# A hybrid block kernel: the first FFN undivided by the second batch, its third weight quantised by VectorE, and the value product ahead of the fourth weighing

**Profiler page.** One profiled execution on the slowest core, in us unless ns is written; L12 is line 12 of the kernel. 1 busy time (PEld: TensorE's weight loads), 2 busy tenths in 40 slices (PEclk: granted clock), 3 DMA queues, 4 the chain that ended last, 5 costly groups with the idle time before them and its releaser, 6 DMA issues.

```text
span 435.2 us, 8785 instructions
## 1 busy us (share of the span) xinstructions
PE 384.7 (88%) x3202; PEld 287.6 (66%) x3202; DVE 353.2 (81%) x683; ACT 174.9 (40%) x290; POOL 201.6 (46%) x260
## 2 busy tenths in 40 slices
PE   5866887598999999999999999999999879879887
PEld 2345565365876786778776887588767667556475
DVE  7896698958987898898889898889887964885745
ACT  3852141162338231843165224813391225403413
POOL 5338217146416741566338432855174413721613
PEclk9999999999999999999999999999999998988989
DMA  6800092058006310461019100930064002700000
GB/s 218 289 2 0 26 123 27 25 73 99 2 2 88 61 50 0 65 85 48 0 34 113 48 0 2 120 50 2 2 87 71 17 2 44 106 26 2 2 26 25
DMA packets 23091, 22.39 MB, mean 51 GB/s; under 512 B 2963, under 2 KB 22547, under 8 KB 23059
## 3 DMA queue, kind: packets, MB, share of 16 engines
q1 hardware_dynamic: 23062, 21.99, 29.0%
HBM read 7.08 MB, written 2.10 MB: 21 GB/s over the span
## 4 chain that ended last, share of the span: by engine, by line
PE 48%; DVE 23%; POOL 13%; ACT 7%; issue 6%; DMA 1%; SPq 1%; DVEq 0%; POOLq 0%; ACTq 0%
PE ffn_ps L1210 12%; PE ffn_side L1224 10%; PE att_ps L1234 7%; POOL pexp L435 6%; ACT pexp L575 4%; PE att_ps L1241 3%; POOL hid_lo L408 3%; PE att_side L1326 3%; DVE h L741 3%; DVE stats L730 3%; POOL rstd L392 2%; PE ffn_side L1173 2%; PE att_side L1313 2%; DVE nmax L845 2%; DVE hid L795 2%
## 5 line engine op out<-in xcount | busy, mean ns | idle before, releaser
L408 POOL TENSOR_TENSOR hid_lo<-hid,hid_hi 128x512 f16<-128x512 f32 x63 | 74.0, 1180 | 76.4 <-ACT hid_hi L548 64.2
L543 ACT ACTIVATE th<-ffn_ps,k_tanh 128x512 f32<-128x512 f32 x64 | 44.3, 693 | 87.6 <-PE ffn_ps L1210 64.9
L435 POOL TENSOR_SCALAR_AFFINE_SELECT pexp<-pexp 128x512 f32<-128x512 f32 x64 | 53.3, 859 | 24.1 <-ACT pexp L575 24.1
L790 DVE SCALAR_TENSOR_TENSOR up<-th,ffn_ps 128x512 f32<-128x512 f32 x64 | 43.4, 678 | 24.5 <-ACT th L543 19.7
L1224 PE MATMUL ffn_side<-wd_q,hid_hi 128*128 128x256 f16 x240 | 54.4, 274 | 5.8 <-POOL hid_lo L408 5.7
L389 POOL TENSOR_SCALAR vs<-mv 128x2 f32<-128x2 f32 x32 | 6.5, 202 | 104.8 <-DVE mv L735 101.7
L1224 PE MATMUL ffn_side<-wd_q,hid_lo 128*128 128x256 f16 x240 | 54.2, 273 | 0.0
L575 ACT ACTIVATE pexp<-att_ps 128x1024 f32<-128x1024 f32 x64 | 48.8, 825 | 4.7 <-PE att_ps L1290 4.7
L795 DVE SCALAR_TENSOR_TENSOR hid<-up,ffn_ps 128x512 f32<-128x512 f32 x64 | 43.8, 684 | 8.3 <-PE ffn_ps L1210 4.5
L548 ACT CAST hid_hi<-hid 128x512 f16<-128x512 f32 x60 | 37.5, 624 | 29.2 <-DVE hid L795 23.5
L845 DVE TENSOR_REDUCE nmax<-att_ps 128x4 f32<-128x1024 f32 x32 | 38.8, 1214 | 0.3 <-PE att_ps L1258 0.2
(11 more groups left out here) (206 smaller groups left out, 872.4 us busy)
## 6 DMA issues: line engine op xcount, KB each, us to landing
w_f<-parts SPq DMA_DIRECT2D x48, 128.0 KB, 4.7
q_even<-parts SPq DMA_DIRECT2D x24, 128.0 KB, 3.9
k_even<-parts SPq DMA_DIRECT2D x24, 128.0 KB, 5.3
xin<-in_x SPq DMA_DIRECT2D x8, 256.0 KB, 2.9
out<-x SPq DMA_DIRECT2D x7, 256.0 KB, 2.2
w_f<-in_w_up SPq DMA_DIRECT2D x1, 1024.0 KB, 8.4
w_f<-in_w_gate SPq DMA_DIRECT2D x1, 1024.0 KB, 10.5
w_f<-in_w_down SPq DMA_DIRECT2D x1, 1024.0 KB, 13.1
```

The lines of the kernel that those rows point to most:

```text
L408: g.tensor_tensor(hid_lo[:, 2 * u:2 * u + 2], hid[:, u % 2], hid_hi[:, 2 * u:2 * u + 2], ALU.subtract).then_inc(s_hlo[f], 1)
L435: g.affine_select(out=blocks, in_=blocks, compare_op=ALU.is_ge, fill=0.0, base=0, pattern=[[0, HG], [1, P]], channel_multiplier=-1).then_i ...
L543: a.activation(th[:, u % 2], ffn_ps[2 * u % 3][:, :], ACT.Tanh, scale=k_tanh[:, 0:1]).then_inc(s_th[f], 1)
L790: v.scalar_tensor_tensor(up1[:, u % 2], th[:, u % 2], 1.0, ffn_ps[k % 3][:, :], ALU.add, ALU.mult).then_inc(s_up1[f], 1)
```

**Old kernel.**

| what | before |
|---|---|
| median of 3 runs | 434.53 us (431.8 to 439.5) |
| profiled execution, its own time | 436.92 us |
| profiled execution, span | 435.2 us |
| mean granted TensorE clock | 0.984 of full speed |
| TensorE (PE) busy | 384.7 us, 88% |
| VectorE (DVE) busy | 353.2 us, 81% |
| GpSimd (POOL) busy | 201.6 us, 46% |
| ScalarE (ACT) busy | 174.9 us, 40% |
| chain that ended last, by engine | PE 48%, DVE 23%, POOL 13%, ACT 7%, issue 6% |

**Task.**

```python
def ternary_quant(w):
    scale = jnp.mean(jnp.abs(w)) + EPS
    return jnp.clip(jnp.round(w / scale), -1.0, 1.0) * scale

x = x + recurrence(layernorm(x))   # maps into 32 complex states, a scan over time, maps out, D * x
x = x + ffn(layernorm(x))          # ternary: (silu(x Wu) * (x Wg)) Wd, 256 -> 1024 -> 256
x = x + attention(layernorm(x))    # 16 heads of 16, causal softmax
x = x + ffn(layernorm(x))
```

**Change tried.** In the first trip all eight up and gate blocks of batch 0 and its down product run without batch 1's transposes and input map between them; these, and batch 1's recurrence on VectorE, come after the down product. GpSimd's `quantise_down` is gone: VectorE quantises all four quarters of the third weight, and the quantisations of all three weights are interleaved anew with the hidden products. ScalarE makes the third weight's signs later. Batch 1's recurrence is split around the norm of batch 0 that feeds the attention, and the order of `low` and the second `first_parts` is exchanged. The dummy products (`stay_busy`) of the first trip are fewer. In `trip`, which runs for batches 1 to 6, `project_v(b + 1)` and its wait for the exponentials stand ahead of `weigh_v(b, 3)`.

```diff
@@ -298,7 +296,7 @@
                         sp.dma_start(rows, src).then_inc(s_st, 16)
 
             def first_stacks():
-                sp.wait_ge(s_down_q, 2)
+                sp.wait_ge(s_quant[2], NE // 2)
                 for m in range(2):
                     for a in range(3):
                         sp.wait_ge(s_first, m * 4 + (1, 3, 4)[a])
@@ -407,15 +405,6 @@
                 pool.wait_ge(s_hhi[f], q * (NE // 2) + u + 1)
                 g.tensor_tensor(hid_lo[:, 2 * u:2 * u + 2], hid[:, u % 2], hid_hi[:, 2 * u:2 * u + 2],
                                 ALU.subtract).then_inc(s_hlo[f], 1)
-
-            def quantise_down(u):
-                pool.wait_ge(s_half, 1)
-                pool.wait_ge(s_sgn[2], u + 1)
-                at = slice(2 * u, 2 * u + 2)
-                mag, sgn_w = (t.rearrange("p (k e) -> p k e", e=D)[:, at] for t in (absw[2], signs[2]))
-                g.tensor_scalar(mag, mag, whalf[:, 2:3], None, ALU.is_gt).then_inc(s_over, 1)
-                pool.wait_ge(s_over, u - 1)
-                g.tensor_tensor(wd_q[:, at], mag, sgn_w, ALU.mult).then_inc(s_down_q, 1)
 
             def add_bias(q, first):
                 pool.wait_ge(s_res[0], q + 1)
@@ -451,14 +440,11 @@
             norm_rstd(1, 0)
 
             def first_trip():
+                for u in range(NE // 2):
+                    hidden_low(0, 0, u)
                 norm_rstd(0, 1)
-                for u in (2, 3):
-                    quantise_down(u)
-                    hidden_low(0, 0, u - 2)
-                hidden_low(0, 0, 2)
-                hidden_low(0, 0, 3)
+                norm_rstd(2, 0)
                 skip(1)
-                norm_rstd(2, 0)
                 norm_rstd(1, 1)
                 hidden_low(0, 1, 0)
                 norm_rstd(0, 2)
@@ -610,28 +596,28 @@
             copy_hT(1, 0)
             act.wait_ge(s_tab, 1)
             a.activation(col[:, 13:14], k_tanh[:, 0:1], ACT.Tanh)
-            sign(2, 0)
-            sign(2, 1)
 
             def first_trip():
                 tanh(0, 0, 0)
-                sign(2, 2)
-                sign(2, 3)
+                sign(2, 0)
+                sign(2, 1)
                 tanh(0, 0, 1)
                 high(0, 0, 0)
-                copy_hT(0, 1)
+                sign(2, 2)
                 tanh(0, 0, 2)
                 high(0, 0, 1)
+                sign(2, 3)
                 tanh(0, 0, 3)
                 high(0, 0, 2)
                 high(0, 0, 3)
+                copy_hT(0, 1)
                 act.wait_ge(s_w, 16 * len(att_weights))
                 a.activation(bq4[:, :], bq_c[:, :], ACT.Copy, scale=HD ** -0.5).then_inc(s_bq, 1)
                 act.wait_ge(s_bq, 1)
                 copy_hT(2, 0)
                 biased(0, 0)
+                biased(0, 1)
                 copy_hT(1, 1)
-                biased(0, 1)
                 tanh(0, 1, 0)
                 tanh(0, 1, 1)
                 high(0, 1, 0)
@@ -967,44 +953,47 @@
             recurrence(0)
             threshold(0)
             v.tensor_scalar(k_tanh[:, :], wscale[:, 0:1], 0.5 / UP, None, ALU.mult).then_inc(s_tab, 1)
-            quantise(0, (0,))
+            quantise(0, (0, 1))
             residual1(0)
             moments(1, 0, x1)
-            quantise(0, (1, 2))
             normalise(1, 0, x1)
-            quantise(0, (3,))
             threshold(1)
             quantise(1, (0,))
             low(1, 0)
-            quantise(1, (1, 2, 3))
+            quantise(1, (1,))
+            quantise(0, (2,))
             dve.wait_ge(s_tot, 3)
             link(v.tensor_scalar(wscale[:, 2:3], att_ps[:, 2, 0:1], 1.0 / (D * FE), Q_EPS, ALU.mult, ALU.add))
             v.tensor_scalar(whalf[:, 2:3], wscale[:, 2:3], 0.5, None, ALU.mult).then_inc(s_half, 1)
             dve.wait_ge(s_half, 1)
 
             def first_trip():
+                hidden(0, 0, (0, 1))
+                quantise(1, (2,))
+                hidden(0, 0, (2, 3))
+                quantise(0, (3,))
+                quantise(1, (3,))
+                hidden(0, 0, (4, 5))
+                quantise(2, (0,))
+                hidden(0, 0, (6, 7))
+                quantise(2, (1, 2, 3))
                 dve.wait_ge(s_x, 32)
                 moments(0, 1, xin)
-                hidden(0, 0, (0,))
-                quantise(2, (0,))
-                hidden(0, 0, (1,))
-                normalise(0, 1, xin)
-                hidden(0, 0, (2,))
-                quantise(2, (1,))
-                hidden(0, 0, (3, 4, 5, 6, 7))
-                recurrence(1)
                 link(v.tensor_scalar(k_down[:, 0:1], wscale[:, 0:1], wscale[:, 1:2], 2.0, ALU.mult, ALU.mult))
                 link(v.tensor_scalar(k_down[:, 1:2], k_down[:, 0:1], wscale[:, 2:3], None, ALU.mult))
+                normalise(0, 1, xin)
                 ffn_residual(0, 0, x1, x2)
                 dve.wait_ge(s_res[0], 1)
                 moments(2, 0, x2)
+                states(1)
+                normalise(2, 0, x2)
+                rotate_back(1)
                 residual1(1)
-                normalise(2, 0, x2)
                 moments(1, 1, x1)
+                first_parts(0)
                 normalise(1, 1, x1)
-                first_parts(0)
+                first_parts(1)
                 low(1, 1)
-                first_parts(1)
                 hidden(0, 1, (0, 1))
                 take_v(0)
                 dve.wait_ge(s_x, 48)
@@ -1214,10 +1203,8 @@
 
             def down(f, q, t, fresh=False):
                 for e in range(NE):
-                    if fresh and e < NE // 2:
+                    if fresh:
                         pe.wait_ge(s_quant[2], e // 2 + 1)
-                    elif fresh:
-                        pe.wait_ge(s_down_q, e // 2 - 1)
                     if t == 0 and e in (0, NE - 2):
                         pe.wait_ge(s_hlo[f], q * (NE // 2) + NE // 2 - (e == 0))
                     for part, src in enumerate((hid_hi, hid_lo)):
@@ -1350,29 +1337,28 @@
             output_map(0)
             stay_busy(8)
             total(1)
-            stay_busy(12)
+            stay_busy(11)
             transpose_norm(1, 0)
             total(2)
-            stay_busy(6, ffn_ps[2])
+            stay_busy(5, ffn_ps[2])
 
             def first_trip():
-                up_gate(0, 0, range(0, 4), fresh=True)
-                transpose_norm(0, 1)
-                up_gate(0, 0, (4, 5), fresh=True)
-                input_maps(1)
-                up_gate(0, 0, (6, 7), fresh=True)
+                up_gate(0, 0, range(NE), fresh=True)
                 down(0, 0, 0, fresh=True)
                 down(0, 0, 1)
-                output_map(1)
-                stay_busy(11)
+                transpose_norm(0, 1)
+                stay_busy(4)
+                input_maps(1)
+                stay_busy(3)
                 transpose_norm(2, 0)
                 stay_busy(3)
                 pe.wait_ge(s_w, 16 * len(att_weights))
                 pe.wait_ge(s_const, 3)
                 project(0, 0)
-                transpose_norm(1, 1)
+                output_map(1)
                 project(0, 1)
                 project_v(0)
+                transpose_norm(1, 1)
                 up_gate(0, 1, (0, 1, 2, 3))
 
             def second_trip():
@@ -1458,9 +1444,9 @@
                     pe.wait_ge(s_up1[1], b * (NE // 2))
                     up_gate(0, b + 2, (0,))
                 weigh_v(b, 2)
-                weigh_v(b, 3)
                 pe.wait_ge(s_exp, b * N2 + N2)
                 project_v(b + 1)
+                weigh_v(b, 3)
                 if rec:
                     pe.wait_ge(s_hid[1], b * (NE // 2))
                     up_gate(0, b + 2, (1,))
```

More of the change, by code:

```diff
@@ L170, in hybrid_block_kernel @@
         s_ones = sem("max_row_ones_ready")
-        s_down_q = sem("last_down_quarters_quantised")
         s_first = sem("first_batch_part_steps")
         s_half = sem("last_threshold_ready")
-        s_over = sem("down_quarters_over_half")
         s_gam = sem("gamma_ready")
```

**Forecast.** The prediction took the chain of waits to run through VectorE and GpSimd in the first trip and TensorE in later ones. It summed 434.5 + 1.4 - 3.3 = 432.6 us, range 428 to 438.

**Outcome.** Change in run time: +0.59%.

The changed kernel took 437.27 us (median of 18 runs, 434.32 to 441.37); the kernel before, beside it, 434.46 us (431.73 to 439.50). The ratio is 1.0059, with a 95% interval of 1.0036 to 1.0083: slower by 2.8 us.

A forecast was written before the change was run, and what follows sets the result against it.

The forecast's parts named there:

- The first FFN ends earlier: First trip, VectorE: without GpSimd's threshold passes, quantising is done near 37.3 and the residual comes at about 40.2, 4.6 us earlier.
- The value product covers the idle time before the fourth weighing: Later trips, TensorE: the value product fills the 0.58 us idle for masks, about 0.55 us per trip, 3.3 over six.
- The first trip loses 1.4 us, give or take 1.5: First trip: the moved recurrence and both splittings delay the second batch's products to 57.6, against 56.19 before.
- the way to the slower side: First trip, down product to second batch's products: TensorE's clock falls, some 10 us of matmuls double, about 442 us; slower by over 2%: 0.04.

**Why the prediction was wrong.**

It forecast 432.6 us, 1.9 us faster, as the sum of a loss of 1.4 us in the first trip and a gain of 3.3 us in the later ones. Measured was 437.27 us, 2.8 us slower than the 434.46 us of the kernel before. The time lies in the range given (428 to 438), the direction was wrong.

- *The first FFN ends earlier.* Right: its residual was forecast at about 40.2 us and came at 40.35, against 44.80 before, and VectorE, forecast to be done with all quantising near 37.3 (the terms given for it add up to 37.7), was done at 37.45. Taking GpSimd's two passes over the third weight out is not where the trace loses time.
- *The value product covers the idle time before the fourth weighing.* Right: 3.3 us were forecast for six trips; with this part alone the kernel took 431.18 us against 434.58, 3.4 us less (ratio 0.9891, 0.9846 to 0.9937), and a steady trip of it took 45.47 us where it was 46.2.
- *The first trip loses 1.4 us, give or take 1.5.* This is the step that failed, by its size. With the first trip's part alone the kernel took 440.99 us, 6.4 us more than before; in the changed kernel this part costs 437.27 - 431.18 = 6.1 us.

The mechanism of the step was the one named: the second batch's recurrence, which ran before in the shadow of the first FFN, is only moved. Its output map, the product on TensorE that brings the states back to 256 channels, now stands behind the first batch's query projection. The low half of its norm, which VectorE makes and the second batch's up and gate products wait for, stands behind both splittings of the first batch's queries and keys. The second batch needs neither the projection nor the splittings. That order is the main cause of the outcome. With the output map put ahead of the query projection and the low half ahead of the second splitting, and nothing else changed, the kernel took 432.22 us: 5.1 of the 6.1 us came back. With the map's exchange alone it took 434.59 us, which makes each of the two exchanges worth some 2 to 3 us, the map's the less certainly, as its interval overlaps that of the changed kernel.

The step was too small for two reasons.

- Even at full clock the second batch's products start later than forecast. With TensorE's gaps filled by 28 more dummy products (matmuls whose results nobody reads), the granted clock was 1.00 in the stretch, yet the first matmul of these products began at 59.20 us and not at 57.6: 3.0 us after the 56.19 of before, and not 1.4. VectorE idled 3.70 us for the output map and 0.76 us for the input map, 4.5 us where twice about 2 were forecast; the other 1.1 us lie by difference mostly in its own work between the residual and the low half, and no run shows in which instructions. The 1.94 us that VectorE idled afterwards for the tanh do not add to this: its first hidden product followed the first matmul by 1.79 us there, by 2.01 before. They are the place where the second splitting stood before. This kernel took 434.36 us, 3.2 us above the 431.18 us of the fourth weighing alone.
- The low clock was left out of the sum and named only as the way to the slower side, at 442 us. It came: after 3.50 us without a matmul, the query projection ran at 1.2 GHz and took 3.49 us instead of 1.97, and the output map stood behind it. Then TensorE waited for the low half, and the first of the second batch's products, begun at 60.98 us, ran at 1.2 GHz too. Filling the gaps alone gave back 2.9 us (437.27 to 434.36). The price that had been put on it, all 10 us of matmuls twice as long, was too high.

The two do not simply add: the orders give back 5.1 us and the filling 2.9, both together 5.2 (432.09 us). With the gaps filled in both kernels, by 28 and by 20 dummy products, the orders are worth 2.3 us (434.36 to 432.09), so the rest of their 5.1 us came back together with the clock's share. How is open. In the traces the low clock, at 0.55 and 0.52 in the stretch of the query projection, delays the start of the third batch's recurrence with either order: 75.07 us against 70.86 with the gaps filled, 4.2 us, where the map stands behind the projection, and 72.18 against 69.00, 3.2 us, where it stands ahead. The second of these traces is of the longest execution with the altered orders (434.33 us), and in the medians the filling gains that kernel only 0.1 us. What is left with both remedies, 432.09 against 431.18 us, is within the intervals of the two; whether the rearranged first trip gains or loses anything by itself against the old one is not shown by any run.

**What to carry to other kernels.**

Work that is taken out of one stage's shadow has to be followed to its new place: what counts is not when the earlier stage ends (4.5 us sooner here) but when the next thing that everybody waits for starts (the second batch's hidden products, 5.4 us later in the trace). In a program that an engine works off in order, put the short instruction that another engine waits for ahead of the long one that only its own successor needs; two such exchanges were worth 5.1 us. And when a rearrangement leaves TensorE without matmuls for some microseconds, put the lower clock into the sum for what stands right behind the gap on the chain, and not for the whole stage: here filling the gaps gave back 2.9 us, where 10 had been priced.

**What the runs showed of the hardware.**

The clock of one and the same program is not granted alike from run to run. The first trip of the kernel before and of the kernel with only the fourth weighing moved are the same instructions. The trace of before shows 1.00 there, that of the other shows this (windows):

```profile
41.00:43.40 2.40, 2.24 (x11) 1.61 (x12) 2.32 (x4) 0.00 (x0) 2.40 (x4) 0.50 0.00 0
43.40:45.80 2.40, 2.40 (x12) 1.72 (x10) 1.22 (x4) 0.00 (x0) 1.27 (x2) 0.50 0.02 4
```

There the first FFN's residual waited 1.11 us for the down product and came at 45.69 us instead of 44.80, and the recurrence of the third batch began 0.9 us later (68.86 against 67.98). The kernel before ran from 431.43 us at a mean granted clock of 0.996 to 436.86 us at 0.980, so single executions of this kernel tell little about 3 us, and the place of a dip in one trace is not its place in all. The Trainium skill, TensorE: Matmul & The Clock Gate, section "What's actually happening", says that the gate's observation runs freely and does not start anew with a kernel, so that the place of a change of clock varies; the two traces of the same first trip, with 1.00 and 0.50 in the same stretch, agree that the place varies.
